# Norms of tiles 0 to 3 ahead of the router columns, those of tiles 4 to 15 in attention's third step

## What was changed

VectorE computes the norms of tiles 0 to 3, together with the scales of context tiles 8 to 15, right after the statistics of tile 3 and ahead of `router_columns`. Of the last three early tiles only tile 5 is depooled in its old place; tiles 6 and 7, and the statistics of 5 to 7, come after `turned_rest(0)`. TensorE makes context products 6 and 7 after it has turned tile 0 instead of ahead of the output-router columns; the late context product in bank 5 gets a wait for depooled tile 7. The second norms cover tiles 4 to 15 instead of 8 to 15, in the same place of VectorE's step 2. ScalarE now waits for them in step 2, ahead of `normed(4)`, which it does there after the exponentials of tile 1 instead of before them.

```diff
@@ scalar
-                if live(n + 2):
+                if live(n + 2) and not (isinstance(n, int) and n == QT - 2):
                     normed(n + 2, j % 2)
                 if live(n - 1):
                     exps(n - 1)
-                if isinstance(n, int) and n == 3:
+                if isinstance(n, int) and n == QT - 2:
                     act.wait_ge(norm_a, 2)
+                    normed(n + 2, j % 2)
@@ vector
+            quarter, other_rows = slice(0, QT), slice(QT, NT)
...
+            def first_norms():
+
+                dve.wait_ge(stat1_ready, QT)
+                moments(EPS_A, quarter)
+                context_squares(H8)
+                rsqrt(slice(H8, NT + QT))
+                nc.vector.sem_inc(rsqrt_ctx, 1)
+                shifted(quarter, norm_a)
...
                 if n == NT - 2:
+                    first_norms()
                     router_columns()
-            for m in range(H8 - 3, H8):
-                depooled(m, early_banks[m % 2])
-            for m in range(H8 - 3, H8):
-                moments_of(m)
+            depooled(H8 - 3, early_banks[(H8 - 3) % 2])
...
-            dve.wait_ge(stat1_ready, H8)
-            moments(EPS_A, first)
-            context_squares(H8)
-            rsqrt(slice(H8, NT + H8))
-            nc.vector.sem_inc(rsqrt_ctx, 1)
-            shifted(first, norm_a)
...
             turned_rest(0)
+            for m in range(H8 - 2, H8):
+                depooled(m, early_banks[m % 2])
+            for m in range(H8 - 3, H8):
+                moments_of(m)
...
                 if isinstance(n, int) and n == 2:
                     dve.wait_ge(stat1_ready, NT)
-                    norms(EPS_A, second, norm_a)
+                    norms(EPS_A, other_rows, norm_a)
@@ tensor
-            for m in range(H8 - 2, H8):
-                early_context(m)
...
                     elif late_banks[m - H8] is bank[6]:
                         pe.wait_ge(wo_ext_ready, 1)
+                    elif late_banks[m - H8] is bank[5]:
+                        pe.wait_ge(b_taken, H8)
...
             output_router_columns()
             turned(0, 0)
+            for m in range(H8 - 2, H8):
+                early_context(m)
             pe.wait_ge(wl_ready, DC)
```

More of the change, by code:

```diff
@@ L982, in context_squares, with norms, shifted @@
                 then(nc.vector.tensor_scalar(ra[:, ctx_at(m):ctx_at(m) + H8], power[:, m:m + H8], 1.0 / DG, EPS_X, ALU.mult, ALU.add))
+            def norms(eps, tiles, signal):
+                rows_of = slice(NT + tiles.start, NT + tiles.stop)
+                moments(eps, tiles)
+                rsqrt(rows_of)
+                shifted(tiles, signal)
+            def shifted(tiles, signal):
+                rows_of = slice(NT + tiles.start, NT + tiles.stop)
+                nc.vector.scalar_tensor_tensor(shift[:, tiles], total[:, tiles], -0.5, rr[:, rows_of], ALU.mult, ALU.mult).then_inc(signal, 1)
+            def first_norms():
[5 more added lines that the diff above has]
+                shifted(quarter, norm_a)
             context_squares(0)
@@ L992, in _ @@
                 if n == NT - 2:
+                    first_norms()
                     router_columns()
-            for m in range(H8 - 3, H8):
-                depooled(m, early_banks[m % 2])
-            for m in range(H8 - 3, H8):
-                moments_of(m)
-            def norms(eps, tiles, signal):
-                rows_of = slice(NT + tiles.start, NT + tiles.stop)
-                moments(eps, tiles)
-                rsqrt(rows_of)
-                shifted(tiles, signal)
-            def shifted(tiles, signal):
-                rows_of = slice(NT + tiles.start, NT + tiles.stop)
-                nc.vector.scalar_tensor_tensor(shift[:, tiles], total[:, tiles], -0.5, rr[:, rows_of], ALU.mult, ALU.mult).then_inc(signal, 1)
+            depooled(H8 - 3, early_banks[(H8 - 3) % 2])
             def late_context(tiles):
```

## The computation

```python
x = x + xattn(layernorm(x), ctx, lens)   # rmsnorm, @ W_in + b_in, plus a depooled (decayed scan, gathered) context of rmsnorm(ctx)
x = x + attn(layernorm(x))               # rmsnorm; q, k, v; 16 heads of 16, causal softmax over 32; Wo; plus the normed input
x = x + ffn(layernorm(x))                # rmsnorm; 8 experts, each takes its top 256 tokens; gelu MLP 256-1024-256; scatter-add
```

## The kernel as it stood

| | |
|---|---|
| median of 3 runs | 354.45 us |
| profiled execution, own time | 353.67 us |
| its span | 351.8 us |
| busy: TensorE, VectorE, ScalarE, GpSimd | 258.4, 245.3, 156.1, 206.0 us |
| share of the ending chain: VectorE, TensorE, issue | 39%, 36%, 12% |

### Profiler output for the unedited kernel

The page is one execution under the profiler, slowest core; times in us unless marked ns, Lnnn a source line. Parts: engine busy times, 40 slices in busy tenths (PEclk is TensorE's granted clock), DMA queues, the critical chain, the costliest instruction groups (busy, mean ns, idle before and its releaser), DMA issues.

```text
span 351.8 us, 9223 instructions
## 1 busy us (share of the span) xinstructions
PE 258.4 (73%) x3413; PEld 213.5 (61%) x3429; DVE 245.3 (70%) x677; ACT 156.1 (44%) x356; POOL 206.0 (59%) x191
## 2 busy tenths in 40 slices
PE   1867938865999999998630112399999989989890
PEld 0655826744676766766410001289999988989890
DVE  3896583598898999999667777544855949557340
ACT  2185816231454544534207600335856836647350
POOL 4749463542565756755201650435889898898743
PEclk9998985986899999999855555569999999999997
DMA  8991000260010000001029530114274675746122
GB/s 252 375 383 65 1 0 0 95 268 2 17 34 21 29 16 15 32 19 34 17 49 329 190 119 2 30 31 151 31 271 77 225 178 148 268 61 193 16 34 30
DMA packets 24737, 36.09 MB, mean 103 GB/s; under 512 B 1920, under 2 KB 19328, under 8 KB 24576
## 3 DMA queue, kind: packets, MB, share of 16 engines
q1 hardware_dynamic: 21632, 31.45, 26.0%
q0 software_dynamic: 3072, 4.20, 7.1%
HBM read 29.35 MB, written 6.29 MB: 101 GB/s over the span
## 4 chain that ended last, share of the span: by engine, by line
DVE 39%; PE 36%; issue 12%; POOL 4%; ACT 3%; DMA 2%; DVEq 1%; SPq 1%; POOLq 0%; ACTq 0%
PE bank L1623 11%; PE bank L1615 8%; DVE CTX L1176 4%; DVE X L1061 3%; PE bank L1357 3%; DVE CTX L1297 3%; PE bank L1449 3%; DVE X L1040 2%; POOL W2l L611 2%; DVE mx L1046 2%; DVE X L1050 2%; PE bank L1488 2%; DVE X L1036 2%; ACT X L738 2%; PE bank L1367 2%
## 5 line engine op out<-in xcount | busy, mean ns | idle before, releaser
L611 POOL TENSOR_TENSOR W2l<-V,W2h 128x1024 fp32r<-128x1024 f32 x16 | 42.1, 2631 | 0.0
L571 POOL TENSOR_TENSOR X<-X,cf 128x512 f32<-128x512 f32 x16 | 16.6, 1040 | 41.5 <-DVE X L1040 37.5
L1623 PE MATMUL bank<-W2h,rounded 128*128 128x256 f32 x128 | 37.0, 289 | 3.5 <-POOL W2l L611 3.5
L1615 PE MATMUL bank<-XETf,CTX 128*128 128x256 f32 x128 | 39.3, 389 | 0.1
L1615 PE MATMUL bank<-rounded,W1h 128*128 128x256 f32 x128 | 38.4, 382 | 0.0
L641 POOL DMA_INDIRECT out<-CTX,IDX x16 | 28.5, 1780 | 14.3 <-DVE CTX L1297 12.2
L1623 PE MATMUL bank<-W2h,HMl 128*128 128x256 f32 x128 | 35.8, 280 | 0.0
L1623 PE MATMUL bank<-W2l,rounded 128*128 128x256 f32 x128 | 35.7, 279 | 0.0
L1449 PE MATMUL bank<-rounded,XTh 128*128 128x512 f32 (+1 forms) x128 | 32.3, 378 | 0.8 <-issue 0.8
L1488 PE MATMUL bank<-w_o,AT 128*128 128x264 f32 x64 | 24.8, 482 | 10.7 <-DVE X L1065 4.4
L807 ACT ACTIVATE bank<-bank,cols 128x256 f32<-128x256 f32 x64 | 26.0, 444 | 14.9 <-PE bank L1615 12.5
(11 more groups left out here) (211 smaller groups left out, 722.1 us busy)
## 6 DMA issues: line engine op xcount, KB each, us to landing
CTX<-in_w SPq DMA_DIRECT2D x16, 512.0 KB, 6.8
V<-in_w SPq DMA_DIRECT2D x8, 1024.0 KB, 5.8
CTX<-in_ctx SPq DMA_DIRECT2D x4, 1024.0 KB, 11.8
X<-in_x SPq DMA_DIRECT2D x4, 512.0 KB, 6.4
out<-RES SPq DMA_DIRECT2D x16, 128.0 KB, 1.7
normed_rows<-RES SPq DMA_DIRECT2D x4, 512.0 KB, 2.9
CTX<-in_b SPq DMA_DIRECT2D x1, 1024.0 KB, 9.4
V<-in_w_qkv SPq DMA_DIRECT2D x1, 768.0 KB, 13.6
```

Source lines behind the costliest of these rows:

```text
L611: nc.gpsimd.tensor_tensor(W2l[:, f, :], W2[:, j, f, :], W2h[:, f, :].bitcast(F32), ALU.subtract).then_inc(w2l_ready, 1)
L1615: last = nc.tensor.matmul(bank[f // 2][:, (f % 2) * CAP:(f % 2 + 1) * CAP], w[:, f * P:(f + 1) * P], x, start=k == 0, stop=k == len(passes ...
L1623: last = nc.tensor.matmul(bank[4 + h][:, 0:D], x[:, f, h * P:(h + 1) * P], w[:, f, :], start=f == 0 and k == 0, stop=f == FC - 1 and k == ...
```

## On the chip

Change in run time: -1.1%.

The kernel after took 349.86 us (median of 4 runs, 347.88 to 351.91) against 354.13 us (median of 4, 353.62 to 354.52). The ratio is 0.9889, 95% interval 0.985 to 0.9929: faster by 1.1%, 3.9 us by the ratio. In a later comparison, on another occasion, the change had 349.86 us (7 runs) against 353.91 us (24 runs, 350.69 to 356.03), ratio 0.991, interval 0.9872 to 0.9948: 3.2 us. One of the 24, the one at 356.03 us, was a slow run (over 1.5% above the fastest) and does not enter the ratio.

A forecast was written before the change was run, and what follows sets the result against it. VectorE was taken to set the pace where the change acts, with TensorE idle 5.21 us for XA of tile 0. The sum was 354.45 - 2.5 (QKV 0 start and clock) + 0.3 (fourth step) = 352.2 us, range 350.8 to 353.8.

The forecast's parts named there:

- the clock's share of the gain: At tile 0's QKV: part of the 2.1 us lost to the low clock comes back, making 2 to 3 us there.
- the start of QKV 0: Start of attention: QKV 0 starts near 53.0 us instead of 54.98, about 2 us earlier.
- The squares-to-shift part: VectorE's norms, from context squares to end of shift: 2.62 us, so the shift ends near 48.1 instead of 53.1.
- The deferred depooling and statistics: VectorE's work on tiles 5 to 7, about 2.2 us, fits into its wait for QKV 0.
- what the fourth step gives back: ScalarE needs the second norms for tile 4; AT about 85.2, output product 85.50, slack 0.3 us: loss 0 to 0.5 us.
- The strongest way to slower: Late tile 4 costs the fourth step over 1 us, low clock over moved products eats the gain: 355.3 us; slower 0.06.

## Review

### Why the prediction was wrong

**The main cause.** The gain comes from the start of attention. In the kernel before, TensorE waited 5.21 us for the norms of eight tiles, whose statistics needed context products 6 and 7. With norms of four tiles only, and these two products behind the turning of tile 0, QKV of tile 0 starts 7.5 us after the last context square instead of 9.5, and more of the work behind it runs at full clock, so that the scores of tile 0 start 2.4 to 3.8 us sooner (18.94 and 17.63 us after the square in two traces, 21.42 and 21.35 before). With the two products put back ahead of tile 0, everything else as in the change, the kernel took 353.1 us, level with the kernel before, against 349.9 us for the change. The early place of the norms is the smaller part: with the four-tile norms computed in the old place, everything else as in the change, QKV 0 started 8.07 us after the square, only 0.5 later than in the change, and the kernel took 350.7 us. That the clock is a cost of its own was shown by filling TensorE's wait in the kernel before with idle work: from the turning of tile 0 to its scores it then took 10.4 us instead of 13.0. (The filler ran 4.4 us too long, so that kernel gained nothing in all: 354.9 us.)

**The step that failed.** It is the clock's share of the gain. Of the 2.5 us in the predicted sum, 2.0 were the earlier start of QKV 0, and so 0.5 the clock. Counted from the last square, the start of QKV of tile 4 came 3.0 us sooner. The earlier start gives 2.0 us of this, and 0.7 are given back in the fourth step. What is left, 3.0 - 2.0 + 0.7 = 1.7 us, is the same TensorE work at a higher clock, over three times the half microsecond.

**Right: the start of QKV 0.** The prediction put it about 2 us sooner, after adding up the norms (2.62 us from the squares to the shift), the router columns, and two context products at the low clock. The squares-to-shift part measured 46.86 - 44.20 = 2.66 us, and QKV 0 came 2.0 us sooner relative to the last square in both traces. The deferred depooling and statistics hid behind QKV 0, as predicted.

**Mis-sized: the clock.** The prediction said that "part of the 2.1 us that tile 0's QKV loses to the low clock comes back too", and so took 2 to 3 us at this point, 2.5 in the sum. From its first start to its end QKV 0 took 2.96 and 4.26 us in two traces of the change, against 4.26 us in both traces of before. Together with the products behind it the clock brought 3.8 - 2.0 = 1.8 us up to the scores of tile 0 in one trace and 2.4 - 2.0 = 0.4 in the other. That other trace gained 1.3 us in the fourth step, where it went from the first output product to QKV 4 in 2.47 us instead of 3.76: its clock was mostly at full there and at the lower level in the first. The windows of the two first traces show the granted clock (columns: stretch, busy time of five engines, clock, DMA share, GB/s), first before:

```profile
48.00:53.00 5.00, 0.56 (x6) 0.47 (x5) 4.36 (x28) 0.00 (x0) 3.59 (x9) 0.70 0.00 0
53.00:58.00 5.00, 3.71 (x10) 2.77 (x11) 0.59 (x3) 4.64 (x11) 2.18 (x3) 0.50 0.00 0
58.00:63.00 5.00, 5.00 (x25) 4.18 (x25) 3.21 (x7) 1.24 (x4) 2.07 (x3) 0.77 0.00 2
```

and after:

```profile
48.00:53.00 5.00, 4.90 (x18) 3.77 (x18) 4.06 (x13) 3.44 (x9) 2.61 (x7) 0.53 0.00 0
53.00:58.00 5.00, 5.00 (x30) 4.15 (x29) 3.76 (x10) 1.34 (x5) 3.68 (x5) 1.00 0.01 2
```

Before, TensorE was busy 0.56 of 5 us and then worked at 0.50, the lower of its two levels (1.2 of 2.4 GHz), for the whole next stretch. After, it is busy from 48 us on and back at full clock by 53. The Trainium skill, page "TensorE: Matmul & The Clock Gate", Part 1, puts it as "the default state is throttled, and activity releases the throttle", and says that the moment of release varies from run to run. The traces agree with both: the same code had its low stretch over the router columns (1.85 us) in one trace, and in the other they ran at full clock (1.03 us) and most of QKV 0 at the low one.

**Mis-sized, and the wrong way there: what the fourth step gives back.** ScalarE needs the second norms for tile 4 already. The prediction followed them through ScalarE's head parts to AT (the attention output that the output product reads), found 0.3 us of slack, and took a loss of 0 to 0.5 us, 0.3 in the sum. It was 0.71 us. AT was ready at 80.13 us, 1.06 us ahead of its product. The loss went through TensorE: tile 4's turning, which waited 2.79 us for XA, stands ahead of the scores of tile 2 and of the output product, and at the low clock the scores took 1.93 us. In the kernel before they took 1.09 and 1.93 us in two traces, and it did not matter, as they were done well ahead of the output product. From the shift of the second norms to the first output product it took 3.60 us, against 2.89 before; with tile 4's wait taken away it was 2.89 us again. The Trainium skill, page "PSUM — Partial Sum Buffer", section "Engine vs sequencer instructions", says that matmuls start and complete in program order; the trace agrees, as the scores started only once the turning had.

**The sum and the range.** The predicted sum was 2.5 - 0.3 = 2.2 us; with the measured terms it is 2.0 + 1.7 - 0.7 = 3.0 us, which is the gain from the last square to QKV 4 in two traces of each kernel (43.78 and 43.63 us before, 40.75 and 40.79 after). That the two traces of the change agree so closely is luck: the clock brought its 1.7 us at another place in each. The measured totals, 3.9 us in the first comparison and 3.2 in the second, agree with 3.0 within their intervals. In the first pair of traces a further 1.25 us lay ahead of the last square. It is the clock's scatter in a stretch that the change leaves alone: from the first scaling of the context to the last square the kernel before took 13.80 us in one trace and 12.12 in the other, as the change did. No prediction from one trace could have had it. The range was drawn round three runs of before that lay within 0.7 us, but of 24 later runs of the same kernel 23 lay anywhere from 350.69 to 355.48 us. It was too narrow on the side of the gain.

**The strongest way to slower** that the prediction named, a late tile 4 in the fourth step together with a low clock over the moved products, did not come. Its first half exists (the wait for the second norms costs 0.71 us); its second, that the low clock over the moved products eats the gain, does not: QKV 0 after them still started 2.0 us sooner, and itself took no longer than before.

### What to carry to other kernels

Where many tiles share one set of narrow operations, ask which tiles the next stage needs first, and which of the waiting engine's own work feeds the others: cutting the set lets that work move behind the first tile. Moving the norms earlier without reordering TensorE brought nothing (353.1 against 353.9 us, ratio 1.000), as TensorE then waited 6.4 us for a bank that VectorE emptied only after the norms. The four-tile norms late, with the two products ahead of the turning, was not run; it is the next thing to try, as it needs neither the early norms nor any product between the turning and QKV 0. When an input of a later tile becomes late, look at everything that stands behind it in TensorE's order, not only at its own consumer.

### What the runs showed of the hardware

- An idle stretch of TensorE cost more than itself: 13.0 us from the turning of tile 0 to its scores after 5.2 us of waiting, 10.4 us for the same work with TensorE kept busy until then.
- The moment at which the low clock begins and ends wanders between executions of one kernel: the eight router-column entries took 1.85 us in one trace of the change and 1.03 in another, QKV 0 2.96 and 4.26 from start to end. The fourth step had it the other way round (3.76 and 2.47 us from its first output product to QKV 4), and QKV 4 started 40.75 and 40.79 us after the last square.
- A stretch of stage 1 took 12.12 or 12.13 us in six of eight traces, of both kernels and their variants, and 13.78 and 13.80 us in the two in which the granted clock was 0.59 and 0.62 between 32 and 36 us.
- Taking 0.71 us out of the fourth step did not show in the median of ten runs, whose scatter was 348.64 to 352.94 us.
